# Late weights loaded one by one between the scatters of an expert layer, in place of all at once in front of them

**Trace summary.** How to read it: one execution, slowest core, us unless ns; L and a number is a source line. 1 busy time by engine, 2 the same in 40 slices (tenths; PEclk the granted TensorE clock), 3 DMA queues, 4 the chain that set the end, 5 groups by cost and what they waited for, 6 DMA issues and landing times. The chain is left out here.

```text
span 1383.6 us, 22245 instructions
## 1 busy us (share of the span) xinstructions
PE 1047.0 (76%) x8821; PEld 828.0 (60%) x8821; DVE 573.9 (41%) x1399; ACT 387.1 (28%) x863; POOL 221.7 (16%) x216
## 2 busy tenths in 40 slices
PE   7887887807978558994399948945997889617994
PEld 7475575403645458984299925434996455516994
DVE  0674944574225865445122246241223355521222
ACT  0534533202324312321044321121221334502221
POOL 0101960111000000021422200002222000131221
PEclk9898898757995778996599969956999789757998
DMA  9400000210020000007654349305443720016443
GB/s 371 111 1 1 1 1 2 46 31 16 0 67 0 0 1 4 4 4 149 184 181 156 108 123 208 59 1 177 149 152 94 152 52 1 1 37 200 143 153 107
DMA packets 55638, 112.43 MB, mean 81 GB/s; under 512 B 6536, under 2 KB 36608, under 8 KB 55408
## 3 DMA queue, kind: packets, MB, share of 16 engines
q1 hardware_dynamic: 39456, 86.80, 22.7%
q0 software_dynamic: 5856, 13.20, 2.8%
q10 hardware_dynamic: 10224, 11.01, 2.6%
HBM read 91.08 MB, written 19.91 MB: 80 GB/s over the span
## 5 line engine op out<-in xcount | busy, mean ns | idle before, releaser
L1957 PE MATMUL psum<-moe_w,moe_hidden 128*128 128x192 f32 x552 | 99.5, 331 | 0.0
L251 PE MATMUL psum<-ident,normed 128*96 128x128 f32 (+1 forms) x168 | 36.6, 356 | 72.3 <-DVE normed L242 57.3
L1957 PEld LDWEIGHTS psum<-moe_w,moe_hidden 128*128 128x128 f32 x552 | 88.6, 190 | 2.9
L2033 DVE TENSOR_SCALAR moe_rows<-psum 128x192 f32<-128x192 f32 x46 | 16.5, 358 | 169.0 <-PE psum L1957 169.0
L1906 POOL DMA_INDIRECT returned_rows<-moe_rows,moe_goes_to x46 | 48.8, 1060 | 189.6 <-DVE moe_rows L2033 189.6
L1942 PE MATMUL psum<-moe_rowsT,moe_w 128*128 128x128 f32 x552 | 72.5, 283 | 8.5 <-ACT moe_rowsT L1982 8.3
L1942 PEld LDWEIGHTS psum<-moe_rowsT,moe_w 128*128 128x128 f32 x552 | 70.2, 199 | 9.8 <-ACT moe_rowsT L1982 8.7
L251 PEld LDWEIGHTS psum<-ident,normed 128*96 128x96 f32 (+1 forms) x168 | 22.6, 163 | 84.4 <-DVE normed L242 44.8
L2018 DVE COPY moe_w<-experts_w 128x1158 f32 (+1 forms) x46 | 35.0, 763 | 51.5 <-issue 29.2
L2004 ACT ACTIVATE moe_hidden<-psum,moe_w 128x128 f32<-128x128 f32 x138 | 38.1, 375 | 61.8 <-PE psum L1947 61.8
L1926 PE MATMUL psum<-ident,moe_rows 128*128 128x128 f32 x46 | 15.1, 327 | 48.2 <-DMA moe_rows<-block_rows 48.2
(11 more groups left out here) (463 smaller groups left out, 2349.0 us busy)
## 6 DMA issues: line engine op xcount, KB each, us to landing
moe_w<-moe_w_dram SPq DMA_DIRECT2D x46, 576.0 KB, 3.8
switch_w<-switch_w_dram SPq DMA_DIRECT2D x23, 576.0 KB, 3.8
block_rows<-zero_row SPq DMA_DIRECT2D x3, 2219.5 KB, 13.4
experts_w<-moe_w_dram SPq DMA_DIRECT2D x2, 2304.0 KB, 19.5
experts_w<-moe_w_dram SPq DMA_DIRECT2D x6, 768.0 KB, 23.6
experts_w<-switch_w_dram SPq DMA_DIRECT2D x1, 4608.0 KB, 35.5
experts_w<-switch_w_dram SPq DMA_DIRECT2D x3, 1536.0 KB, 39.0
patches<-patches_dram ACTq DMA_DIRECT2D x8, 512.0 KB, 11.9
```

Source lines behind the costliest of these rows:

```text
L251: last = pe.transpose(jobs.bank(key)[0:n, i * P:(i + 1) * P], self.XN[:, 2 * q + i, lo:lo + n], self.c.ident[:, :])
L1957: last = pe.matmul(c.bank[2 * u][:, 0:D], hid[b % 2][:, m, :], r2[b % RING2][:, m, :], start=(m == 0), stop=(m == FT - 1))
L2033: nc.vector.tensor_scalar(xs[:, b, 1:1 + D], c.bank[2 * (b % RING)][:, 0:D], 1.0, None, ALU.mult).then_inc(s["outputs_taken"], 1)
```

**Old kernel.**

| | before |
|---|---|
| time, median of 3 runs | 1389.3 us (1388.27 to 1391.72) |
| the profiled execution's own time | 1385.39 us |
| its span in the profile | 1383.6 us |
| PE (TensorE matmul) busy | 1047.0 us, 76% |
| DVE (VectorE) busy | 573.9 us, 41% |
| ACT (ScalarE) busy | 387.1 us, 28% |
| POOL (GpSimd) busy | 221.7 us, 16% |
| mean moved by DMA | 81 GB/s |

**Computes.**

```python
logits = xf @ gate_w.T
probs = jax.nn.softmax(logits, axis=-1)
top_w, top_i = jax.lax.top_k(probs, TOP_K)              # TOP_K = 2
...
padded = jnp.zeros((E, cap, D), x.dtype).at[se, pos].set(xf[pt])
hidden = jax.nn.gelu(jnp.einsum('ecd,edh->ech', padded, w1) + b1[:, None, :], approximate=False)
out = jnp.einsum('ech,ehd->ecd', hidden, w2) + b2[:, None, :]
...
# the layer behind it (test-time training), per chunk
out = (jax.nn.silu(x @ w0) * (x @ w2)) @ w1
```

**Patch.** The seven loads are no longer the first thing in GpSimd's program. After the scatter of block b (for b from 0 to 6) GpSimd issues the load of one weight. A slice of the list of names past its end is empty, so the other blocks and the other two expert layers load nothing. The order of the seven stays: four weights of 384 KB for the layer directly behind, then 576, 144 and 144 KB for a later attention layer.

```diff
-def experts_in_blocks(c, name, block_expert, K, E, func, b1=False, affine=None, meanwhile=None, load_next=None):
+def experts_in_blocks(c, name, block_expert, K, E, func, b1=False, affine=None, meanwhile=None, load_next=()):
...
             @block.gpsimd
             def _(pool):
-                if load_next:
-                    load_next(pool)
                 for b in range(BLOCKS):
                     if b in first_group_of:
                         pool.wait_ge(s["numbered"], first_group_of[b] + 1)
                     pool.wait_ge(s["outputs_taken"], b + 1)
                     at = bass.IndirectOffsetOnAxis(ap=goes_to[:, b:b + 1], axis=0)
                     nc.gpsimd.indirect_dma_start(c.returns, at, xs[:, b, 1:1 + D], None).then_inc(soft["returned"], 16)
+                    c.load_weights(pool, load_next[b:b + 1])
...
-    def load_rest(queue):
-        c.load_weights(queue, TTT_LATE + LATE)
-
...
     top2_ffn(c, "moe1", c.tile["moe1_gate"], ACT.Gelu, 1e-9, norm, True, c.tile["moe1_b2"],
-             load_experts_in_route=lambda sp: load_experts(c, sp, "moe1", 8, b1=True), load_next=load_rest)
+             load_experts_in_route=lambda sp: load_experts(c, sp, "moe1", 8, b1=True), load_next=TTT_LATE + LATE)
```

More of the change, by code:

```diff
@@ L2044, in top2_ffn @@
 def top2_ffn(c, name, router, func, eps, then, b1=False, b2=None, affine=None, load_experts_in_route=None,
-             load_next=None):
+             load_next=()):
     nc = c.nc
```

**Estimate beforehand.** The prediction took the first expert layer's start as bound by transfers, the rest by TensorE; its one term, -5.5 us, perhaps slightly less, gave 1383.8 us, between 1381.0 and 1388.0 (faster by over 0.3% 0.70, within 0.3% 0.26, slower 0.04).

**After the run.** New time over old: 0.9951, so close to no change.

The changed kernel takes 1381.89 us (median of 20 runs, 1377.76 to 1386.33) where the kernel before takes 1389.3 us (median of 20 runs, 1383.39 to 1392.41). The ratio is 0.9951, with a 95% interval of 0.9939 to 0.9964: by the ratio 6.8 us faster (5.0 to 8.5 us; 1389.3 times 0.0049, 0.0036 and 0.0061). The profiled execution's span is 1380.1 us; PE is busy for 1048.9 us of it (1047.0 us before).

What follows compares the result with a forecast made beforehand.

Steps and rivals of the forecast that it cites:

- the hold on ScalarE: Start of first expert layer: ScalarE's five row-load issues hold it 13.08 us, and TensorE waits for nothing else there.
- the late weights' transfers: Start of first expert layer: seven late weights share saturated DMA engines (share 1.04) with rows and second-layer weights, 2400 KB.
- the moved loads cost TensorE nothing: In seven blocks of the first expert layer: TensorE, busy for 50.00 of 50 us, should stay so.
- the estimate was 0.7: Seven blocks with the moved loads: DMA share rises from 0.46 to 0.7, by some 80 GB/s.
- The rival: Seven blocks each lose 1 us through delayed second-layer weights or scatters, giving back 7 us, near 1390.8 us; no separate chance.
- The size of the term: Start of first expert layer: the hold shortens by 5.5 to 6.6 us, all on the path.

**Why the prediction was right, and what it had too small.**

The main cause: the late weights, 2400 KB loaded by GpSimd at the start of the layer, kept ScalarE's last issue of a row load from ending for 11 to 12 us, and ScalarE could not copy out the rows that TensorE had already turned. With the loads moved, the five issues took 4.62 and 5.00 us in two profiles, where they had taken 13.08 and 14.00 us, and TensorE started the first block 8.5 and 9.0 us sooner, counted from ScalarE's first issue. This time, in which ScalarE is kept by its own issues, is the hold, and it is nearly all of the change: the layer became 9.3 us shorter in the first pair of profiles (122.4 to 113.1) and 10.9 us in the second (122.7 to 111.9).

How the late weights slowed the rows stands in the packets of the three queues. In the kernel before, from 680 to 692, SyncE's queue (q1), GpSimd's (q0) and ScalarE's rows (q10) moved nearly the same number of packets, and the rows' are the smallest:

```profile
q1 hardware_dynamic: 385, 1.61, 47.9%
q0 software_dynamic: 393, 1.56, 45.5%
q10 hardware_dynamic: 391, 0.30, 10.5%
```

In the 12 us that begin 2 us after ScalarE's first issue, the rows moved 1005 packets in the kernel before (675 to 687) and 2721 in the changed one (682 to 694), where GpSimd's queue moved nothing; in the second pair of profiles 1020 and 2617. The changed kernel's queues from 682 to 694:

```profile
q10 hardware_dynamic: 2721, 2.06, 56.1%
q1 hardware_dynamic: 576, 2.36, 49.6%
```

What exactly lets the last issue end isn't shown: 1265 and 1284 of the rows' 3024 packets had moved by its end in the two profiles of the kernel before, 805 and 895 in those of the changed one.

- That the hold on ScalarE, and not TensorE's work or VectorE's copies, set the start of the layer: right. With three of the five row loads given to SyncE and all late weights left in front, ScalarE was free after 0.92 us, and TensorE started 5.33 us after the first issue instead of 13.76.
- That the hold came from the late weights' transfers, which share the saturated DMA engines with the rows: right. With seven issues left in front but an eighth of the bytes the hold was 5.54 us, and with all the bytes in one go behind the rows it was 6.18 us. Saturation by itself isn't the harm: after the change the share is 1.03 and 1.04 from 684 to 692. Neither the number of GpSimd's issues nor the spreading over blocks mattered: those two kernels had ratios of 0.9953 (0.9925 to 0.9981) and 0.994 (0.9918 to 0.9963) to the kernel before, the change itself 0.9951 (0.9939 to 0.9964).
- That the moved loads cost TensorE nothing where they now run: right. The DMA share in the blocks that carry the loads was 0.76, 0.86 and 0.61 (the estimate was 0.7), TensorE was busy for 10.00 of 10 us in each of these windows, and from the first output to the last the layer took 98.5 us before and after. The rival, 1 us lost in each of seven blocks, didn't occur, nor was TensorE slowed by all the loads in one burst, where the DMA share was 1.03 from 700 to 710 and TensorE busy for all 10 us.
- The size of the term: too small. The forecast of 5.5 to 6.6 us took the hold of the two later expert layers, 7.56 and 6.45 us, as what would remain. What remained was 4.62 us, while the later layers still showed 7.08 and 6.02 us in the same execution. So they were not the floor for this one; why their holds are longer isn't known. The hold fell by 8.5 and 9.0 us, 1.9 to 3.5 us more than the forecast.
- Ahead of the first output there is a second, smaller part. From TensorE's first block to the first output it took 10.1 us before and 9.3 us after in the first pair of profiles, 9.5 and 7.7 us in the second, because the granted clock rose from half to full at another point of this stretch. Before, TensorE had stood idle for 8.27 us ahead of its first block, and the clock was at half (0.50) until 690 and 0.52 from 690 to 692, 3.3 to 5.3 us into it; from 692 on it was full. After, TensorE had turned rows right up to the first block, and the clock was 0.79 in the window from 2.6 to 4.6 us into it. The windows, before and then after (length, busy PE, PEld, DVE, ACT, POOL, clock, DMA share, GB/s):

```profile
690.00:692.00 2.00, 2.00 (x16) 1.78 (x15) 0.00 (x0) 0.75 (x3) 0.00 (x0) 0.52 1.02 258
```

```profile
688.00:690.00 2.00, 2.00 (x19) 1.65 (x19) 0.00 (x0) 0.50 (x2) 0.00 (x0) 0.79 1.04 398
```

But in the second profile of the changed kernel the full clock was there with the first block, without any edit. So these 0.8 and 1.8 us can't be put down to the change alone.
- The total: 1383.8 us was forecast and 1381.89 us measured. That it came so near is in part luck: the one term of the sum was too small, and less of the gain shows in the kernel's time than in the layer. By the ratio the kernel gains 6.8 us (5.0 to 8.5), and in the profiles the layer gains 9.3 and 10.9 us. No place was found where the difference is given back: from the layer's last output to the end of the span it was 588.3 and 589.9 us before, 586.9 and 589.0 us after. But the parts outside vary by 8 us between executions in which they do the same work, and there are two profiles of each kernel against 20 timed runs. The kernel with all late weights in one burst behind the rows shows no such difference: its layer is 8.4 and 8.7 us shorter than in the two profiles of the kernel before (114.0 against 122.4 and 122.7), and by its ratio it gains 8.3 us (5.1 to 11.4). So it may be no more than the spread of single executions, and stays open.

That rows came late was not the loss. With the late weights issued by SyncE behind its four blocks of second-layer weights, the last chunk of rows landed 26.7 us after its issue, where it had taken 25.7 us before and 13.1 us after the change; yet the hold was 4.34 us, and the layer took 113.8 us. In the profiles the first four blocks' rows were enough to start, and the rest has time while those are computed, if its issue isn't put off as well: where SyncE issued the later rows itself, behind its four weights, TensorE paused for 5.16 us at block 6, and the layer took 119.6 us.

The Trainium skill, page "DMA: Bandwidth & Descriptors", section "Issuing engines are not separate DMA queues", says that starting DMAs from several engines saves only the issuing time, "which is usually small relative to the DMA itself". In this trace the issuing time was not small: before the change, one issue of 482.5 KB took 10.98 us of the 25.7 us until its landing, and it was the issuing time, on an engine with other work to do, that set the start of the layer.

**What to carry to other kernels.**

An engine that issues transfers and also computes can lose time in the issue itself: look for one issue far longer than its neighbours (10.98 us beside a median of 0.53 us here), and for a wait of that engine that ends by "issue". Loads that nobody needs soon are best kept out of the stretch in which such an engine issues what it needs next; behind it they may come in one burst, as long as the engine that sets the pace has its own data far enough ahead. A layer elsewhere in the program without the disturbance gave the direction of the gain here, and too small a size (5.5 to 6.6 us against 8.5 and 9.0).

**What the runs showed of the hardware.**

The time that an issue holds its engine and the time until its data land are two things. With 2400 KB more on the DMA engines, the last chunk of rows landed about as late whether the bytes came from GpSimd's queue (25.7 us) or from SyncE's (26.7 us), but the hold was 13.08 us in the one case and 4.34 us in the other, where the late weights were issued 3.4 us later (676.36 - 671.63 = 4.73 us after ScalarE's first issue, against 674.2 - 672.9 = 1.3 us).

Queues that were all busy moved nearly equal numbers of packets, though their packets differ in size. In the kernel before, three queues moved 385, 393 and 391 packets in 12 us, SyncE's and GpSimd's of about 4 KB each and the rows' of about 770 bytes (1.61, 1.56 and 0.30 MB). With the late weights on SyncE's queue, two queues moved 405 and 404 packets in 6 us (1.33 and 0.31 MB). The Trainium skill, page "DMA: Bandwidth & Descriptors", section "Queues, rings and completion order", says that each engine takes turns between queues by packets. Both traces agree with it, if the profile's packets are those that the page means. A queue of small packets then gets the smaller share of the bytes: the rows had 0.30 of 3.47 MB. In the changed kernel, where only these two queues are busy and SyncE's weights come with gaps, the rows and SyncE moved 164 and 162 packets from 688 to 690, but 389 and none from 682 to 683. No run here varied the size of the packets.
